# Node tables written in 13 parts, source scores spread by TensorE, and index rows loaded first, in a four-layer graph network

## The chip, the cores and the metric

One NeuronCore of a Trainium2 chip runs the whole network in one launch. The metric is the device time of that launch in microseconds. Before the change it is 5299.18 us, the median of three runs (5298.54 to 5305.39).

## What is computed

6250 nodes with 128 features, 100,000 edges sorted by target node, and four layers. Each takes a normalised copy of `x` and adds its result to `x`:

```python
h = jnp.maximum(_layernorm(x, axis=-1), 0.0)
x = x + layer(h, ...)
```

Layer 0 averages the neighbours' `h` and scales a small two-layer network by it. Layer 1 computes a message per edge from both end nodes and 128 edge features. Layer 3 is an attention with four heads. The change bears most on layer 2, an attention in which every edge (src, dst) carries the target's row to its source:

```python
h = x @ W
values = (h @ a_src)[src] + (h @ a_dst)[dst]
e_a = jnp.where(values > 0, values, ALPHA * values)
edge_e = jnp.exp(e_a - jnp.max(e_a))
rowsum = jax.ops.segment_sum(edge_e, src, num_segments=N)
h_prime = jax.ops.segment_sum(edge_e[:, None] * h[dst], src, num_segments=N)
h_prime = h_prime / (rowsum[:, None] + EPS)
return jax.nn.elu(h_prime)
```

## The kernel before, in words

The nodes lie in 52 blocks of 128 (49 of them real), 13 groups of four blocks. The edges are cut into pairs of a tile of 128 edges and a block that it touches, 830 pairs in all. Five pairs make a unit; a unit is worked on at a time.

**Node tables.** Layers 0 and 2 gather node rows by index, so the rows must first be in DRAM: `table0` (128 columns) and `table2` (130 columns). GpSimd's `gather` (L523 to L542) issues one indirect DMA per pair, L540, and copies the next five indices with `stage` (L516). There are four buffers of five pairs: a buffer's gathers wait until the segment matmuls of the unit that used it are done. So GpSimd can issue 20 gathers ahead and then needs TensorE (L730 in layer 0, L865 in layer 2).

**Layer 0.** ScalarE normalises the 13 groups into `Hn` (`norm_h`, L1062), SP then writes the whole of `Hn` to `table0` (L452), and GpSimd starts gathering once that has landed (L546). Meanwhile VectorE and TensorE count a histogram of the edges (L1427, L693), VectorE clears `ACC` (L1449), and only then the units begin.

**Layer 2's projection.** For each group (`norm_project`, L1067, and `project`, L796): ScalarE normalises four blocks (L1057), VectorE copies them into `group` (`put`, L1443), TensorE turns them (`turn_group`, L700), ScalarE copies the turned rows from PSUM into `hT` (L1071), TensorE multiplies them with the weights (L804, two matmuls of two blocks each), and ScalarE copies the results into `ACC` (L1230). Columns 0 to 127 are `h`, column 128 (`D`) the source score, column 129 the target score. The two score columns come from the weights folded with the attention vector (L946 to L948). In TensorE's order the next group's turn comes right behind this group's matmuls.

**After the projection.** VectorE waits for the last group, copies the source scores out (L1815), and sets column 128 to one (L1816), so that the same sum that adds up `h` also counts the row sum. SP then sends, in this order: `table2` whole (L473), the 6656 source scores one element at a time (L474), a broadcast of them to all 128 partitions in `BT` (L477, which waits for L474 to land), and the rows of `src` and `dst` that layer 3's scan needs (L481 to L486). Each of `src` and `dst` goes as one transfer of 127 rows and one of the last row; `dst` goes a second time, shifted by one. VectorE waits for all of these (L1822), prepares the scan (L1824 to L1833), waits for the table, clears `ACC` (L1835), waits for `BT` (L1836), and starts the units.

**Layer 2's units** (`attend`, in each engine's part): VectorE sums for each pair the source score by a mask on `BT` (L1844), adds the gathered target score (L1856), makes one-hot rows (L1471) and the running maximum. ScalarE turns scores into weights and scales the gathered rows, columns 0 to 128 (L1250). TensorE multiplies one-hot rows with them (`segment2`, L865), and VectorE adds the result to the block's rows of `ACC` (L1707 to L1711).

The order on each engine is written out by hand, with semaphores: `s_tab[k]` counts landed table writes (16 for each), `s_h[k]` normalised groups, `s_p2c` projected half groups, `s_scanfree` says that the scan's buffers are cleared, `s_scan` and `s_prev` count its loaded rows. On SP a wait holds everything behind it. SP's scan loads stand behind the two transfers of the scores:

```python
sp.dma_start(score2.rearrange("(b j) -> j b", j=P), small[:, 8, :],
             allow_slow_non_contiguous=True).then_inc(s_sc2, 16)
sp.wait_ge(s_sc2, 16)
sp.dma_start(btw, score2.partition_broadcast(P)).then_inc(s_sc2, 16)

sp.wait_ge(s_scanfree, 1)
```

## Time and profile before

| | us |
|---|---|
| median of three runs | 5299.18 |
| the profiled execution | 5310.49 |
| its span | 5308.7 |
| GpSimd busy | 3516.4 (66%) |
| VectorE busy | 3029.5 (57%) |
| TensorE busy | 2870.2 (54%) |
| ScalarE busy | 1403.6 (26%) |
| layer 2's projection, first to last group | 3389.0 to 3441.4 |
| layer 2's units, first score to last gather issued | 3542.1 to 4599.8 |

The profile is that of one execution. Its times are microseconds from the start of the span. In its rows PE is TensorE, PEld its weight loads, DVE VectorE, ACT ScalarE, POOL GpSimd and SP the engine that issues most DMAs; a q behind a name is that engine's issuing of DMAs or its sequencer. L540 is line 540 of the kernel. A bracket at the end of a row of a timeline says how long the engine was idle before, and what ended that. PEclk is the clock that TensorE was granted, as a share of full speed; 0.50 is 1.2 GHz and 1.00 is 2.4 GHz. An fp32 matmul shows as two.

### The profile page before, as it was taken

To read this page: it belongs to the slowest core of one execution; us is meant where nothing else is said; L and a number is where in the kernel's file an instruction comes from. 1 tells how busy PE (TensorE), PEld (TensorE's weight loads), DVE (VectorE), ACT (ScalarE), POOL (GpSimd) and SP (SyncE) were. 2 spreads that over 40 slices of the span, in tenths; PEclk is the share of its full clock that TensorE was granted. 3 is DMA by queue.
4 is the path that set the end of the run, shared out by engine and by line. 5 is a ranking of instruction groups with operands and counts; after the bars stand their busy time and mean duration, and the time that the engine had idled before them with its cause. 6 is when DMAs were issued, how large, how long until landed. Compare 5 with 4: busy or idle time off the path is not lost.

```text
span 5308.7 us, 88912 instructions
## 1 busy us (share of the span) xinstructions
PE 2870.2 (54%) x17803; PEld 2421.0 (46%) x17804; DVE 3029.5 (57%) x8954; ACT 1403.6 (26%) x3758; POOL 3516.4 (66%) x4307
## 2 busy tenths in 40 slices
PE   5655545450566666665777775215555555435540
PEld 1444434340366666665666775214444444324430
DVE  6755555558422222223677776526666666649995
ACT  1000000001222222221677774313333333331110
POOL 1777777770177777777888880037777777557763
PEclk7776666665888888888999997555555555568785
DMA  2122222220033333333333330052222222210001
GB/s 62 44 51 52 52 52 52 52 52 6 24 101 99 100 99 99 99 100 88 87 84 85 84 85 4 12 71 52 52 52 52 52 52 52 35 29 3 3 3 37
DMA packets 368367, 301.46 MB, mean 57 GB/s; under 512 B 89220, under 2 KB 326484, under 8 KB 367814
## 3 DMA queue, kind: packets, MB, share of 16 engines
q0 software_dynamic: 92960, 164.77, 12.5%
q1 hardware_dynamic: 271268, 134.99, 10.9%
q10 hardware_dynamic: 4098, 1.25, 0.1%
q8 instruction: 13, 0.21, 0.0%
q14 instruction: 28, 0.23, 0.0%
HBM read 234.29 MB, written 69.71 MB: 57 GB/s over the span
## 4 chain that ended last, share of the span: by engine, by line
POOL 35%; issue 26%; PE 16%; DVE 9%; DMA 7%; ACT 3%; SPq 2%; POOLq 2%; DVEq 1%; ACTq 0%
POOL mrow L540 11%; POOL rows L540 10%; DMA messages<-mrow,pidx 6%; POOL messages L576 5%; POOL edge L643 5%; PE PS L889 4%; PE PS L901 3%; PE PS L876 2%; POOL idxs L516 1%; PE PS L804 1%; POOL mrow L651 1%; ACT turned L1176 1%; DMA score<-small 1%; PE PS L680 1%; PE PS L700 1%
## 5 line engine op out<-in xcount | busy, mean ns | idle before, releaser
L576 POOL DMA_INDIRECT messages<-mrow,pidx x830 | 816.4, 984 | 331.3 <-issue 247.2
L540 POOL DMA_INDIRECT rows<-table,idxs x840 | 804.5, 958 | 308.5 <-issue 203.1
L540 POOL DMA_INDIRECT mrow<-table,idxs x830 | 795.5, 958 | 229.3 <-issue 202.5
L822 PE MATMUL PS<-ident,onehot 128*128 128x128 f32 x830 | 237.8, 319 | 375.1 <-DVE onehot L1471 364.9
L1604 DVE TENSOR_SCALAR mrow<-pay 128x10 f32 (+1 forms) x166 | 27.3, 164 | 713.6 <-DMA messages<-mrow,pidx 713.6
L1463 DVE TENSOR_TENSOR ACC<-ACC,PS 128x129 f32 x830 | 239.7, 289 | 333.3 <-PE PS L730 231.3
L1471 DVE TENSOR_TENSOR onehot<-PS,dst_rel 128x640 f32<-128x640 f32 x474 | 387.1, 817 | 15.2 <-PE PS L865 3.1
L643 POOL DMA_INDIRECT edge<-table,idxs x306 | 297.4, 972 | 86.5 <-issue 77.6
L889 PE MATMUL PS<-Hn,turned 128*128 x1680 | 233.5, 287 | 163.6 <-ACT turned L1176 163.6
L822 PEld LDWEIGHTS PS<-ident,onehot 128*128 128x128 f32 x830 | 132.2, 159 | 404.9 <-DVE onehot L1471 205.3
L730 PE MATMUL PS<-rows,onehot 128*128 128x129 f32 x840 | 171.9, 375 | 234.9 <-DMA rows<-table,idxs 143.8
L1844 DVE SCALAR_TENSOR_TENSOR lnp<-iota,dst_rel,BT 128x128 f32<-128x128 f32 x845 | 294.4, 349 | 2.1 <-issue 1.2
L889 PEld LDWEIGHTS PS<-Hn,turned 128*128 128x128 f32 x1680 | 202.2, 193 | 203.1 <-issue 203.1
L730 PE MATMUL PS<-mrow,onehot 128*128 128x129 f32 x820 | 163.8, 369 | 223.8 <-DMA mrow<-table,idxs 166.2
L730 PEld LDWEIGHTS PS<-rows,onehot 128*128 128x128 f32 x840 | 151.8, 274 | 247.6 <-issue 236.7
L963 PE MATMUL PS<-ident,small 128*1 128x128 f32 x168 | 62.6, 373 | 370.7 <-DVE small L1863 370.7
L730 PEld LDWEIGHTS PS<-mrow,onehot 128*128 128x128 f32 x820 | 144.5, 268 | 236.1 <-issue 232.3
L1110 ACT ACTIVATE ACC<-ACC 128x6656 f32<-128x6656 f32 x1 | 5.8, 5760 | 907.4 <-DVE ACC L1511 907.4
L865 PE MATMUL PS<-rows,onehot 128*128 128x129 f32 x840 | 210.2, 436 | 62.5 <-ACT rows L1250 38.0
L823 PE MATMUL PS<-ident,edge 128*128 128x128 f32 x830 | 234.4, 314 | 0.0
L865 PE MATMUL PS<-mrow,onehot 128*128 128x129 f32 x840 | 210.2, 436 | 42.7 <-ACT mrow L1250 24.2
L1241 ACT ACTIVATE small<-PS 128x1 f32<-128x1 f32 x168 | 28.8, 171 | 760.8 <-PE PS L969 760.8
(462 smaller groups left out, 8756.9 us busy)
## 6 DMA issues: line engine op xcount, KB each, us to landing
edge<-in_edge_attr_dram SPq DMA_DIRECT2D x830, 64.0 KB
rows<-messages SPq DMA_DIRECT2D x280, 66.0 KB
mrow<-messages SPq DMA_DIRECT2D x280, 66.0 KB, 1.9
pay<-messages SPq DMA_DIRECT2D x280, 66.0 KB, 1.9
rows<-table,idxs POOLq DMA_INDIRECT x840, 2.5
mrow<-table,idxs POOLq DMA_INDIRECT x830
messages<-mrow,pidx POOLq DMA_INDIRECT x830
edge<-table,idxs POOLq DMA_INDIRECT x306, 2.4
```

What stands on the lines that cost most here:

```text
L540: nc.gpsimd.indirect_dma_start(rings[h // 2][:, j % R, 0:width], None, table[:, :], bass.IndirectOffsetOnAxis(idxs[:, j:j + 1], 0)).then_i ...
L576: nc.gpsimd.indirect_dma_start(messages[:, :], bass.IndirectOffsetOnAxis(pidx[:, j:j + 1], 0), mrow[:, j, :], None, bounds_check=E - 1, oo ...
L643: nc.gpsimd.indirect_dma_start(g8[:, j, :], None, table3[:, :], bass.IndirectOffsetOnAxis(idxs[:, j:j + 1], 0)).then_inc(s_row3[k], 16)
L730: last = nc.tensor.matmul(seg_ps(h, q), onehot[:, h * H + q, :], (rows, mrow)[r][:, h * H + q, 0:129], start=True, stop=True)
L822: nc.tensor.transpose(turn_ps(q)[:, 0:P], onehot[:, h * H + q, :], ident[:, :])
L823: last = nc.tensor.transpose(turn_ps(q)[:, P:2 * P], edge[:, h * H + q, :], ident[:, :])
L865: last = nc.tensor.matmul(seg_ps(h, q), onehot[:, h * H + q, :], (rows, mrow)[u // 2][:, h * H + q, 0:129], start=True, stop=True)
L889: last = nc.tensor.matmul(own_ps(q), tw[:, (h * H + q) * P:(h * H + q + 1) * P], Hn[:, bass.ds(blocks[q], 1), :].rearrange("p a f -> p (a ...
L901: last = nc.tensor.matmul(seg_ps(h, q), hot1[u][:, q, :], ring1[u][:, q, 0:129], start=True, stop=True)
L1463: last = v.tensor_tensor(to, to, seg_ps(h, q), ALU.add)
L1471: v.tensor_tensor(onehot[:, h * H:h * H + H, :], counts[:, 0:P].unsqueeze(1).to_broadcast([P, H, P]), keys.unsqueeze(2).to_broadcast([P, H ...
L1844: done(v.scalar_tensor_tensor(lnp[:, q, :], iota[:, 0:P], src_relS[:, bass.ds(H * n + q, 1)], BT[:, bass.ds(blocks[q], 1), :].rearrange("p ...
```

## The change

- `table0` and `table2` go out in 13 writes of four blocks each, every one as soon as its group is there (`rows_out`); those who wait for a table wait for 16 x 13.
- SP sends the scan's index rows ahead of `table2`.
- The source scores no longer go through DRAM. In each group of layer 2's projection TensorE multiplies `hT` with the folded source weights, broadcast to all 128 columns, so that every partition of `PS[6]` gets the scores of the group's 512 nodes, and VectorE copies them into `BT` (`take_scores`).
- The score columns change places: column 128 is now the target score and column 129 the constant one, set by VectorE before the projection. Projection matmuls and their copies shrink from 130 to 129 columns; scaling, segment matmuls and additions in the units grow from 129 to 130.

```diff
-        def seg_ps(h, q):
-            return PS[2 * h + q // 3][:, 160 * (q % 3):160 * (q % 3) + 129]
+        def seg_ps(h, q, width=129):
+            return PS[2 * h + q // 3][:, 160 * (q % 3):160 * (q % 3) + width]
...
-            sp.wait_ge(s_h[0], GROUPS)
-            sp.dma_start(table0.rearrange("(b j) f -> j b f", j=P), Hn[:, :, :]).then_inc(s_tab[0], 16)
+            def rows_out(table, of, g):
+                sp.dma_start(table[4 * g * P:(4 * g + 4) * P, :].rearrange("(b j) f -> j b f", j=P), of[:, 4 * g:4 * g + 4, :]
+                             ).then_inc(s_tab[0 if of is Hn else 2], 16)
+            for g in range(GROUPS):
+                sp.wait_ge(s_h[0], g + 1)
+                rows_out(table0, Hn, g)
...
-            sp.wait_ge(s_store2, 1)
-            sp.dma_start(table2.rearrange("(b j) f -> j b f", j=P), ACC[:, :, :]).then_inc(s_tab[2], 16)
-            sp.dma_start(score2.rearrange("(b j) -> j b", j=P), small[:, 8, :],
-                         allow_slow_non_contiguous=True).then_inc(s_sc2, 16)
-            sp.wait_ge(s_sc2, 16)
-            sp.dma_start(btw, score2.partition_broadcast(P)).then_inc(s_sc2, 16)
             sp.wait_ge(s_scanfree, 1)
...
+            for g in range(GROUPS):
+                sp.wait_ge(s_p2c, 2 * g + 2)
+                rows_out(table2, ACC, g)
             sp.wait_ge(s_zero, 1)
...
-            pool.wait_ge(s_tab[2], 16)
+            pool.wait_ge(s_tab[2], 16 * GROUPS)
...
                         last.then_inc(s_p, 1)
+                    if k == 2:
+                        if not first(i):
+                            pe.wait_ge(s_score2c, i)
+                        nc.tensor.matmul(PS[6][:, :], WA[:, 1, 1:2].to_broadcast([P, P]), hT, start=True, stop=True
+                                         ).then_inc(s_score2, 1)
                     if i is not GROUPS - 1:
                         turn_next(k, i + 1)
...
-                    last = nc.tensor.matmul(seg_ps(h, q), onehot[:, h * H + q, :],
-                                            (rows, mrow)[u // 2][:, h * H + q, 0:129], start=True, stop=True)
+                    last = nc.tensor.matmul(seg_ps(h, q, 130), onehot[:, h * H + q, :],
+                                            (rows, mrow)[u // 2][:, h * H + q, 0:130], start=True, stop=True)
...
-            project(2, waf[:, 0:130], 130, s_p2c)
+            project(2, waf[:, 0:129], 129, s_p2c)
...
-                load(WA[:, 3, k:k + 1], L2_gnn_attn[0, k * D:(k + 1) * D].rearrange("(f a) -> f a", a=1), 2)
+                load(WA[:, 3, 1 - k:2 - k], L2_gnn_attn[0, k * D:(k + 1) * D].rearrange("(f a) -> f a", a=1), 2)
...
-                        last = nc.scalar.activation(ring_of[:, j, 0:129], ring_of[:, j, 0:129], ACT.Copy,
+                        last = nc.scalar.activation(ring_of[:, j, 0:130], ring_of[:, j, 0:130], ACT.Copy,
...
-                    to = ACC[:, bass.ds(blocks[q], 1), 0:129].rearrange("p a f -> p (a f)")
+                    to = ACC[:, bass.ds(blocks[q], 1), 0:130].rearrange("p a f -> p (a f)")
...
             v.memset(scan_prev, -1).then_inc(s_scanfree, 1)
+            v.memset(ACC[:, :, D + 1], 1.0)
             stats(X, 4)
...
                 put(Hn, i, s_put, s_t, 2)
+                if not first(i):
+                    take_scores(i - 1)
+            def take_scores(i):
+                dve.wait_ge(s_score2, i + 1)
+                v.tensor_copy(BT[:, bass.ds(4 * i, 4), :].rearrange("p a f -> p (a f)"), PS[6][:, :]).then_inc(s_score2c, 1)
             repeat(dve, GROUPS, project2)
-            dve.wait_ge(s_p2c, 2 * GROUPS)
-            step(v.tensor_copy(small[:, 8, :], ACC[:, :, D]))
-            v.memset(ACC[:, :, D], 1.0).then_inc(s_store2, 1)
+            take_scores(GROUPS - 1)
...
-            dve.wait_ge(s_tab[2], 16)
+            dve.wait_ge(s_tab[2], 16 * GROUPS)
             step(v.memset(ACC[:, :, :], 0.0))
-            dve.wait_ge(s_sc2, 32)
+            dve.wait_ge(s_score2c, GROUPS)
```

## Rows read from the trace of the kernel before

**Rows 1.** The page, part 4: shares of the chain by engine.
```profile
POOL 35%; issue 26%; PE 16%; DVE 9%; DMA 7%; ACT 3%; SPq 2%; POOLq 2%; DVEq 1%; ACTq 0%
```
**Rows 2.** Timeline of POOL, layer 2: start us, us, what, idle before and its releaser.
```profile
3466.34 1.07 POOL L540 DMA_INDIRECT rows<-table,idxs  x1 [0.86 <-POOL idxs L516]
...
3553.80 0.95 POOL L540 DMA_INDIRECT rows<-table,idxs  x1 [62.29 <-PE PS L865]
...
4598.82 0.96 POOL L540 DMA_INDIRECT mrow<-table,idxs  x1 [0.16 <-issue]
```
**Rows 3.** Timeline of PE, the first segment matmuls of layer 2.
```profile
3550.34 2.49 PE L865 MATMUL PS<-rows,onehot 128*128 128x129 f32 x10 [1.48 <-ACT rows L1250]
```
**Rows 4.** POOL's stretch from the 21st gather on: window, length, busy, PEclk, DMA share, GB/s.
```profile
3553.80:4599.80 1046.00, 819.01 (x984) 0.50 0.23 52
```
**Rows 5.** Timeline of DVE around the projection of layer 2.
```profile
3372.94 0.71 DVE L1806 MEMSET payS<- 128x782 int32 x1
...
3441.43 0.21 DVE L1815 COPY small<-ACC 128x52 f32<-128x52 f32 x1 [3.62 <-ACT ACC L1230]
...
3529.42 0.15 DVE L1824 TENSOR_SCALAR pidx<-pay 128x1 int32<-128x1 int32 x1 [87.33 <-DMA payS<-in_dst_dram]
...
3535.26 5.69 DVE L1835 MEMSET ACC<- 128x6760 f32 x1 [1.48 <-issue]
```
**Rows 6.** Timeline of SP's issues in the same stretch.
```profile
3441.89 0.39 SPq L473 DMA_DIRECT2D table<-ACC  x1
...
3484.35 15.71 SPq L482 DMA_DIRECT2D pay<-in_src_dram  x1
```
**Rows 7.** The chain in order of time, the same stretch: start us, us, what.
```profile
3442.33 41.25 DMA score<-small
...
3516.63 12.66 DMA payS<-in_dst_dram
```
**Rows 8.** DMA issues: count, KB each, median us from issue to landing.
```profile
table<-ACC SPq DMA_DIRECT2D x1, 3380.0 KB, 23.2
table<-Hn SPq DMA_DIRECT2D x1, 3328.0 KB, 13.2
...
table<-mrow SPq DMA_DIRECT2D x1, 208.0 KB, 2.0
```
**Rows 9.** Timeline of POOL, layer 0: its 21st gather.
```profile
159.62 0.95 POOL L540 DMA_INDIRECT rows<-table,idxs  x1 [13.62 <-PE PS L730]
```
**Rows 10.** Timeline of PE, layer 0: matmuls of 512 columns at either clock.
```profile
179.03 1.97 PE L714 MATMUL PS<-turned,WA 128*64 128x512 f32 x2
...
189.79 1.07 PE L714 MATMUL PS<-turned,WA 128*64 128x512 f32 x2
```
**Rows 11.** Groups of DVE by line and form: count, busy us, mean ns, idle before.
```profile
L1709 DVE TENSOR_TENSOR ACC<-ACC,PS 128x129 f32 x504 | 142.8, 283 | 1.1 <-issue 0.2
...
L1584 DVE TENSOR_TENSOR CT<-PS,WA 128x128 f32 x48 | 13.4, 279 | 0.0
...
L1498 DVE TENSOR_SCALAR BT<-PS 128x512 f32 x11 | 7.6, 692 | 5.9 <-PE PS L719 5.2
```
**Rows 12.** Timeline of PE, layer 2's projection: turns at the full, then at the half clock.
```profile
3414.71 0.66 PE L700 MATMUL PS<-ident,edge 128*128 128x128 f32 x4 [0.96 <-DVE edge L1443]
...
3418.26 0.69 PE L700 MATMUL PS<-ident,edge 128*128 128x128 f32 x4 [0.96 <-DVE edge L1443]
...
3421.84 1.11 PE L700 MATMUL PS<-ident,edge 128*128 128x128 f32 x4
...
3425.84 1.12 PE L700 MATMUL PS<-ident,edge 128*128 128x128 f32 x4
```
**Rows 13.** Windows: length; busy of PE, PEld, DVE, ACT, POOL; PEclk, DMA share, GB/s.
```profile
3389.00:3408.50 19.50, 13.95 (x52) 10.79 (x52) 2.13 (x5) 14.05 (x42) 0.00 (x0) 0.50 0.00 0
3408.50:3419.00 10.50, 5.47 (x36) 4.16 (x36) 1.28 (x3) 8.20 (x28) 0.00 (x0) 0.99 0.00 0
...
1370.70:1412.90 42.20, 32.80 (x120) 19.38 (x120) 21.86 (x91) 14.81 (x50) 0.00 (x0) 1.00 0.00 0
```

More of the change, by code:

```diff
@@ L142, in gnn_kernel @@
         messages = nc.dram_tensor("messages", [E, ROW], F32, kind="Internal").ap()
-        score2 = nc.dram_tensor("score2", [NB * P], F32, kind="Internal").ap()
         seg_sum = nc.dram_tensor("seg_sum", [P * SC, 4], F32, kind="Internal").ap()
@@ L379, in gnn_kernel @@
         s_bn, s_bnsum, s_bnsd = sem("s_bn"), sem("s_bnsum"), sem("s_bnsd")
-        s_store2 = sem("s_store2")
-        s_sc2 = sem("s_sc2")
+        s_score2, s_score2c = sem("s_score2"), sem("s_score2c")
         s_fold2, s_folded2 = sem("s_fold2"), sem("s_folded2")
@@ L545, in _ @@
             pool.wait_ge(s_tables, 1)
-            pool.wait_ge(s_tab[0], 16)
+            pool.wait_ge(s_tab[0], 16 * GROUPS)
             stage(idxs[:, 0:H], src_idx, 0)
@@ L1048, in norm_begin @@
                 act.wait_ge(s_nm, k + 1)
-                if k in (1, 3):
-                    act.wait_ge(s_tab[k - 1], 16)
+                if k == 1:
+                    act.wait_ge(s_tab[0], 16 * GROUPS)
+                if k == 3:
+                    act.wait_ge(s_tab[2], 16 * GROUPS)
                 act.sem_inc(s_idleA, 1)
@@ L1229, in project2 @@
                     for q in (2 * half, 2 * half + 1):
-                        last = nc.scalar.activation(ACC[:, bass.ds(4 * i + q, 1), :].rearrange("p a f -> p (a f)"),
-                                                    PS[2 + q][:, 0:130], ACT.Copy)
+                        last = nc.scalar.activation(ACC[:, bass.ds(4 * i + q, 1), 0:129].rearrange("p a f -> p (a f)"),
+                                                    PS[2 + q][:, 0:129], ACT.Copy)
                     last.then_inc(s_p2c, 1)
@@ L1703, in add @@
                 def add(q):
-                    to = ACC[:, bass.ds(blocks[q], 1), 0:129].rearrange("p a f -> p (a f)")
+                    to = ACC[:, bass.ds(blocks[q], 1), 0:130].rearrange("p a f -> p (a f)")
                     if q == 0:
-                        done(v.scalar_tensor_tensor(to, to, fade[:, h:h + 1], seg_ps(h, 0), ALU.mult, ALU.add))
+                        done(v.scalar_tensor_tensor(to, to, fade[:, h:h + 1], seg_ps(h, 0, 130), ALU.mult, ALU.add))
                     elif q < H - 1:
-                        done(v.tensor_tensor(to, to, seg_ps(h, q), ALU.add))
+                        done(v.tensor_tensor(to, to, seg_ps(h, q, 130), ALU.add))
                     else:
-                        v.tensor_tensor(to, to, seg_ps(h, q), ALU.add).then_inc(s_acc2, 1)
+                        v.tensor_tensor(to, to, seg_ps(h, q, 130), ALU.add).then_inc(s_acc2, 1)
                 return add
@@ L1855, in attend @@
                     dve.wait_ge(s_row[u], landed(2, i + 1, u))
-                    done(v.tensor_tensor(sv[:, part], sv[:, part], (rows, mrow)[u // 2][:, part, D + 1], ALU.add))
+                    done(v.tensor_tensor(sv[:, part], sv[:, part], (rows, mrow)[u // 2][:, part, D], ALU.add))
                     if before:
@@ L1896, in _ @@
             dve.wait_ge(s_fin2a, 1)
-            step(v.scalar_tensor_tensor(small[:, 6, :], small[:, 6, :], 9e-15, ACC[:, :, D], ALU.mult, ALU.add))
+            step(v.scalar_tensor_tensor(small[:, 6, :], small[:, 6, :], 9e-15, ACC[:, :, D + 1], ALU.mult, ALU.add))
             step(v.reciprocal(small[:, 6, :], small[:, 6, :]))
```

## The prediction, written before the changed kernel was run

> **What bounds the kernel now.** I read the page's chain first, then the chain and the engine timelines around the start of layer 2, then GpSimd's timeline through its attention loop and layer 0. GpSimd holds 35% of the chain [rows 1]: it issues indirect gathers, one after another, 840 of them in layer 2. The first 20 go from 3466.34 to 3491.51. Then GpSimd stands still for 62.29 us, until matmuls free a buffer, and 820 more run from 3553.80 to 4599.8 [rows 2]. The matmuls that free it are the first of L865, which end at 3552.83 [rows 3]. The 820 gathers take 1046.0 us, 1.276 each [rows 4]; the first 20, with nothing beside them, took 25.17/20 = 1.259. So from 3553.80 on GpSimd is practically never held up: **the layer ends 1046 us after the 21st gather starts**, and the question is when that gather can start.
>
> It starts late because VectorE waits. VectorE sees the last projected group at 3441.43 and then idles 87.33 us, until 3529.42; 23.41 us after that the first matmuls of L865 are through [rows 3, 5]. The chain names the wait: SP sends table 2 at 3441.89, then the scores element by element, 41.25 us; the broadcast into BT follows, and behind it the index rows for the later scan, of which L482 alone occupies SP 15.71 us. The last lands 12.66 us after 3516.63, at 3529.29 [rows 6, 7]. Table 2 itself lands 23.2 us after its issue, at 3465.1 [rows 8], and the first gather starts 1.24 us later.
>
> **Table 0 in parts.** The single write takes 13.2 us [rows 8] and the gathers follow it. But in layer 0 GpSimd, after its first 20 gathers, waits 13.62 us for matmuls of L730, until 159.62 [rows 9], and these wait for VectorE's histogram and its clearing of ACC, neither of which needs the table. Parts make the table ready some 10 us earlier and that wait some 10 us longer. I take zero; a few tenths of a gain or a loss are excluded by nothing. Twelve more issues of 0.4 us lie on SP, which has nothing else before layer 1.
>
> **Index rows first.** Seven transfers move past table 2. Their buffers are cleared at 3373.65 [rows 5]. Before, they took 44.9 us from L482's issue to the last landing, so they end near 3419, 22 us before VectorE needs them. SP holds the first parts of table 2 behind them: two issues of 15.7 us make it free at about 3405, with up to three parts due; these follow at once, and the last is due only near 3441. I cost it at zero; the cover is the rest of the projection, and past it each us would count.
>
> **Table 2 in parts.** Only the last part's landing matters. Its bounds are 2.0 us (the 208 KB of table 3) and 13.2 us (the whole of table 0) [rows 8]. Taking 2.0 as fixed and the other 11.2 us over 13 parts, 0.86, gives **2.9 us**; a part of 260 KB is nearest to the 208 KB row. The Trainium skill's page "DMA: Bandwidth & Descriptors" (section "Bandwidth") speaks against cutting: it wants 1 MiB per transfer for three quarters of the peak rate. By it 13 parts would use the engines worse than one write; with parts due every 4 us the sum would come out the same.
>
> **Scores by TensorE.** Removed are the element writes, the 3.3 MB broadcast and a copy. Added are 13 matmuls of 128x512 fp32 and 13 copies of 128x512 from PSUM. The nearest matmul is L714, of that width: 1.97 us at the half clock, 1.07 at the full [rows 10]. The copy is of L1498's form, 0.692 us [rows 11]; VectorE idles over 3 us in each group [rows 5], which hides all but the last. The matmul stands ahead of the next transpose. A group takes 4.00 us at the half clock with TensorE back to back, and 3.55 at the full, where TensorE waits 0.96 us for VectorE [rows 12]. With the matmul: 4.00 + 1.97 = 5.97, and 3.55 + 1.07 - 0.96 = 3.66. The clock was 0.50 for the first 19.5 us, 0.99 for 10.5, then low again. In the high stretch TensorE was busy 5.47/10.5 = 52%; with three more matmuls of 1.07 it is 80%, and in layer 1 32.80/42.2 = 78% went with a clock of 1.00 throughout [rows 13]. So I take the same 19.5 low us (3.27 groups) and then the full clock: 19.5 + 9.73 x 3.66 = 55.1, less the last score matmul, which no copy of ScalarE waits for: 54.0 against 52.4 now, **1.6 us lost**. The last projected group is ready at 3443.0.
>
> **Wider operands** (129 to 130 columns in scaling, matmuls and adds): under 1% of each, on engines that wait for gathers in the loop. Zero, and the bound is in rival (d).
>
> **Sum.** Table 2 lands at 3443.0 + 0.1 + 2.9 = 3446.0, 19.1 us earlier. The first gather goes at 3447.2, the 21st 25.5 us later, at **3472.7**. VectorE: the last score matmul and copy end some 1.4 us after 3443.0, small memsets take 0.3, and L1824 starts at 3444.7, 84.7 us earlier; the buffer comes free at 3552.83 - 84.7 = 3468.1, before GpSimd asks. Late next is therefore GpSimd itself, which now runs through. The gain is 3553.80 - 3472.7 = **81.1 us**. The profiled execution took 5310.5 us (span 5308.7), so 5229.4. The median of the runs shown is 5299.2, which is 11.3 lower; I carry that offset: **5218.1 us**.
>
> **Rivals.**
> (a) The clock does not stay up. If it goes low, high, low, high for 19.5, 10.5, 20.6 and 10.5 us, 13 groups take 64.3 us, less 2.0: 9.9 lost instead of 1.6, 5226. At the half clock throughout, 13 x 5.97 - 2.0 = 75.6, 23.2 lost: 5240. For it: the present pattern, which fell back after 10.5 us. Against: layer 1. The other way, the full clock from the start gives 13 x 3.66 - 1.07 = 46.5, 5.9 gained instead of 1.6 lost: 5210.6. The Trainium skill's page "TensorE: Matmul & The Clock Gate" (part 1) says that activity releases the throttle, which by itself would make this last case the rule; the low stretches here, with TensorE busy most of the time, don't bear it out.
> (b) The start is held. VectorE's clearing of ACC, 5.69 us [rows 5], now runs beside gathers, which no row shows; if it holds GpSimd for its whole length, 5224. If the last part takes the 13.2 us of the whole, 10.3 more: 5228.
> (c) The new order does not help: the index rows are so slow that they, and SP behind them, outlast the projection. It decides from 22 us over their present time. At twice the present, 89.8 us, they end at 3463.5 and VectorE starts 18.8 us later than in my sum, 14.2 of it beyond GpSimd: 5232.
> (d) **Slower than before**: the wider adds keep GpSimd from issuing. The place is L1707 to L1711, five adds per unit of five gathers. If each held GpSimd for its 0.283 us [rows 11], 164 units would lose 1.4 each, 233 us: 5451. It decides from a mean gather of 1.276 + 81.1/820 = 1.375 us. Against: an even width from PSUM is in the trace, L1584 at 128 columns with 0.279 us, no quicker than L1709 at 129 with 0.283 [rows 11], so 130 opens no other mode. The Trainium skill's page "SBUF — State Buffer" (section "Who interferes with whom") has VectorE block GpSimd's descriptor writing in its two-port modes and gives two-source adds no such mode; by it, too, these adds are harmless.
>
> **How the numbers follow.** The forecast, with the clock up as early as now or earlier and the gathers running on, gets 60%: 5209 to 5225. Clock lost again (a) 25%, (b) 8%, (c) 3%, (d) 3%, anything else 1%. The range reaches from the early clock, 5210.6, to the half clock throughout, 5240, each with a few us for the spread of the runs and for the last part's lower bound: 5209 to 5243. A measurement of this kernel can tell about 0.2%, 10.6 us, from no change. Only (d) ends slower: faster 0.96, same 0.01, slower 0.03.
>
> **What would show it.** Index rows issued near 3374 and landed by 3419; 13 writes of table 2, the last landing 3 us after its issue; VectorE's 87 us before L1824 gone; GpSimd's 62 us gone to under 1; gathers still at 1.276; projection groups of 5.9 us, then 3.7. Layer 0's 21st gather stays at 159.6. The forecast is wrong if GpSimd still waits for L865, if the 21st gather starts after 3485, or if the cadence of gathers changes.

## The result and the profile after

The changed kernel takes **5222.55 us** (median of four runs, 5218.85 to 5224.48); the kernel before, beside it on the same chip, 5300.23 (5298.54 to 5305.39). The ratio is 0.9848, interval 0.9837 to 0.986: 77.7 us gained, between 74 and 86. The forecast was 5218.1, within 5209 to 5243. The profiled execution of the changed kernel took 5222.65 us, span 5220.8, so it lies at the median.

GpSimd's timeline in layer 2, the counterpart of [rows 2]:

```profile
3444.66 0.51 POOL L517 COPY idxs<-pos_idx 128x5 int32<-128x5 int32 x1 [246.48 <-DMA table<-ACC]
3446.03 1.25 POOL L541 DMA_INDIRECT rows<-table,idxs  x1 [0.86 <-POOL idxs L517]
...
3471.90 1.04 POOL L541 DMA_INDIRECT rows<-table,idxs  x1 [0.30 <-issue]
...
4515.52 0.96 POOL L541 DMA_INDIRECT mrow<-table,idxs  x1 [0.16 <-issue]
```

The 21st gather no longer names a matmul as its releaser: the 62.29 us of [rows 2] have become 0.30 us of issue. It starts at 3471.90; the forecast said 3472.7. TensorE's timeline has the matmuls that free the buffer, and a window from the 21st gather on stands for the cadence (columns as in [rows 4], with every engine's busy time and count):

```profile
3463.96 2.51 PE L871 MATMUL PS<-rows,onehot 128*128 128x130 f32 x10 [1.45 <-ACT rows L1258]
```
```profile
3471.90:4516.50 1044.60, 566.81 (x2124) 458.72 (x2124) 668.20 (x3431) 391.28 (x1640) 817.55 (x984) 0.50 0.23 52
```

The buffer is free at 3466.5, 5 us before GpSimd asks. The 820 gathers take 1044.6 us, 1.274 each against 1.276 [rows 4]. VectorE's timeline:

```profile
3399.49 0.69 DVE L1827 COPY BT<-PS 128x512 f32 x1 [1.81 <-PE PS L811]
...
3442.00 0.69 DVE L1827 COPY BT<-PS 128x512 f32<-128x512 f32 x1 [2.65 <-PE PS L811]
...
3442.98 0.15 DVE L1837 TENSOR_SCALAR pidx<-pay 128x1 int32<-128x1 int32 x1
...
3448.82 5.69 DVE L1848 MEMSET ACC<- 128x6760 f32 x1 [1.48 <-issue]
```

L1837 is the old L1824. It starts at 3442.98 with no wait in front of it, so the index rows had landed by then. The 87.33 us ahead of it [rows 5] are gone, since SP's timeline has the index rows first and the parts of table 2 behind them:

```profile
3376.29 0.32 SPq L478 DMA_DIRECT2D pay<-in_src_dram  x1
3376.67 6.11 SPq L479 DMA_DIRECT2D pay<-in_src_dram  x1
...
3383.29 14.88 SPq L479 DMA_DIRECT2D pay<-in_dst_dram  x1
...
3400.15 41.91 SPq L451 DMA_DIRECT2D table<-ACC  x13
```

The last part of table 2 is issued at 3441.7 and has landed when GpSimd's copy starts at 3444.66: just under 3 us, as the page's DMA list has it for all 13 (count, KB each, median us to landing; the list has 2.3 for the parts of table 0):

```profile
table<-ACC SPq DMA_DIRECT2D x13, 260.0 KB, 3.0
```

**One point came out other than forecast: TensorE's clock.** Its timeline through the first groups (L701 turns a group's transposed input, L811 is the added matmul):

```profile
3393.75 1.09 PE L701 MATMUL PS<-ident,edge 128*128 128x128 f32 x4 [2.34 <-DVE edge L1451]
3395.52 2.09 PE L805 MATMUL PS<-WA,turned 128*128 128x129 f32 x8 [0.69 <-ACT turned L1079]
3397.40 1.92 PE L811 MATMUL PS<-turned,WA 128*128 128x512 f32 x2
3399.11 1.06 PE L701 MATMUL PS<-ident,edge 128*128 128x128 f32 x4
3400.94 1.15 PE L805 MATMUL PS<-WA,turned 128*128 128x129 f32 x8 [0.77 <-ACT turned L1079]
3401.93 1.02 PE L811 MATMUL PS<-turned,WA 128*128 128x512 f32 x2
3403.06 0.66 PE L701 MATMUL PS<-ident,edge 128*128 128x128 f32 x4
...
3406.62 0.66 PE L701 MATMUL PS<-ident,edge 128*128 128x128 f32 x4
```

L811 takes 1.92 us once and 1.02 from then on (two records each, as L714 has in [rows 10]). From L701 to L701 the groups take 5.36, 3.95 and then 3.56 us; the forecast had 5.97 at the half clock and 3.66 at the full. Windows (columns as in [rows 13]) show the clock at half (1.2 GHz) until 3400.3, which is 6.6 us after the first transpose, and full (2.4 GHz) to the end of the loop. In the kernel before it was 17.4 us after the first transpose (the 19.5 us of [rows 13] are counted from 3389.0):

```profile
3391.00:3400.00 9.00, 5.97 (x20) 4.14 (x20) 1.36 (x3) 4.82 (x14) 0.00 (x0) 0.50 0.09 29
3400.00:3441.70 41.70, 31.30 (x165) 18.91 (x164) 12.49 (x23) 32.14 (x105) 0.00 (x0) 1.00 0.30 91
```

Layer 0 is as it was: the table is ready at 105.81, and the 21st gather starts at 160.12, against 159.62 [rows 9], after a longer wait:

```profile
160.12 0.95 POOL L541 DMA_INDIRECT rows<-table,idxs  x1 [24.67 <-PE PS L731]
```

**A ruler for comparing traces.** Layers 0 and 1 end at slightly different times in each trace, over a range of some 10 us, whatever layer 2 holds. So below, times in layer 2 are counted from the start of layer 1's last step on VectorE, `X<-X,BT`:

```profile
3361.87 7.09 DVE L1795 TENSOR_TENSOR X<-X,BT 128x6656 f32<-128x6656 f32 x1
```

Before, it starts at 3359.26. The 21st gather is then 194.54 us behind it before and 110.03 after: 84.5 us gained. The whole difference of the two spans, 5308.7 - 5220.8 = 87.9, is these 84.5, less the 2.6 that layers 0 and 1 took longer, plus 6.0 from the 21st gather to the end. Run 1 below, which has the kernel before in layer 2, is by 3.5 of these 6.0 us shorter in the same stretch, so more than half of the 6.0 is spread between traces and not the change.

### The profile page after: what moved, and what is told of

Same layout as the page of the kernel before. It is cut to its first block, busy times and chain, and to the rows that moved or that the text cites. A ratio compares the mean times of both kernels' runs of the same rounds, so it can differ in the third digit from the quotient of the medians.

```text
span 5220.8 us, 89010 instructions
## 1 busy us (share of the span) xinstructions
PE 2872.9 (55%) x17829; PEld 2415.3 (46%) x17830; DVE 3040.1 (58%) x8966; ACT 1402.0 (27%) x3758; POOL 3511.0 (67%) x4307
## 4 chain that ended last, share of the span: by engine, by line
POOL 36%; issue 26%; PE 16%; DVE 9%; DMA 6%; ACT 3%; POOLq 2%; DVEq 1%; SPq 1%; ACTq 0%
POOL mrow L541 11%; POOL rows L541 11%; DMA messages<-mrow,pidx 6%; POOL messages L577 5%; POOL edge L644 5%; PE PS L895 4%; PE PS L907 4%; PE PS L882 2%; POOL idxs L517 1%; PE PS L805 1%; POOL mrow L652 1%; ACT turned L1184 1%; PE PS L681 1%; DVE mrow L1404 1%; POOL pidx L517 1%
## 5 line engine op out<-in xcount | busy, mean ns | idle before, releaser
L731 PE MATMUL PS<-rows,onehot 128*128 128x129 f32 x840 | 171.5, 375 | 232.4 <-DMA rows<-table,idxs 163.1
L731 PE MATMUL PS<-mrow,onehot 128*128 128x129 f32 x820 | 165.0, 371 | 226.2 <-DMA mrow<-table,idxs 169.6
L731 PEld LDWEIGHTS PS<-rows,onehot 128*128 128x128 f32 x840 | 151.4, 274 | 245.4 <-issue 231.2
L871 PE MATMUL PS<-rows,onehot 128*128 128x130 f32 x840 | 211.5, 438 | 61.3 <-ACT rows L1258 36.5
L871 PE MATMUL PS<-mrow,onehot 128*128 128x130 f32 x840 | 211.4, 438 | 40.3 <-ACT mrow L1258 24.0
L1173 ACT ACTIVATE turned<-PS 128x512 f32<-128x512 f32 (+1 forms) x249 | 113.1, 527 | 435.1 <-PE PS L829 429.1
L871 PEld LDWEIGHTS PS<-rows,onehot 128*128 128x128 f32 x840 | 187.8, 332 | 84.2 <-issue 84.2
```

What stands on the lines that cost most here:

```text
L731: last = nc.tensor.matmul(seg_ps(h, q), onehot[:, h * H + q, :], (rows, mrow)[r][:, h * H + q, 0:129], start=True, stop=True)
L871: last = nc.tensor.matmul(seg_ps(h, q, 130), onehot[:, h * H + q, :], (rows, mrow)[u // 2][:, h * H + q, 0:130], start=True, stop=True)
```

## The experiments

Eleven kernels ran; the one that measures writes by themselves (5 below) is not in the table: it ran once, and its time, 5286.9, holds five extra writes. The kernel without the added matmul leaves out part of the result. "Mark" is the start of the 21st gather of layer 2 less the start of layer 1's last step.

| kernel | median us | before beside it | ratio (interval) | mark us |
|---|---|---|---|---|
| before | | | | 194.54 |
| after | 5222.55 | 5300.23 | 0.9848 (0.9837, 0.986) | 110.03 |
| after, again (run 10) | 5223.44 | 5302.92 | 0.985 (0.9835, 0.9865) | 111.62 |
| after, a third time (run 10) | 5221.45 | 5299.31 | 0.9855 (0.9839, 0.987) | 111.59 |
| table 0 in parts alone | 5303.41 | 5303.5 | 0.9998 (0.9989, 1.0007) | 190.29 |
| index rows first alone | 5255.51 | 5303.5 | 0.9917 (0.9902, 0.9932) | 142.84 |
| after, index rows last | 5255.25 | 5303.5 | 0.9917 (0.9902, 0.9933) | 144.99 |
| after, table 2 whole | 5240.62 | 5303.5 | 0.9887 (0.9872, 0.9902) | 127.86 |
| after, no added matmul | 5225.76 | 5302.92 | 0.9859 (0.9842, 0.9876) | 112.95 |
| index tables and clears later | 5225.35 | 5302.92 | 0.9851 (0.9835, 0.9866) | 110.71 |
| same, first copy ahead of the wait | 5221.52 | 5302.92 | 0.9843 (0.9829, 0.9857) | 110.59 |
| index tables later, clears first | 5214.43 | 5299.31 | 0.9838 (0.9824, 0.9851) | 103.93 |

The three traces of the changed kernel have marks of 110.03, 111.62 and 111.59, mean 111.1. Their spread of 1.6 us comes from the clock: in the first trace it rose one group earlier (run 6). A difference in the mark under 2 us says nothing unless the rows show its cause.

**1. Table 0 in parts, alone**, on the kernel before. (Not shown: those who wait for the table wait for 16 x 13.)

```diff
-            sp.wait_ge(s_h[0], GROUPS)
-            sp.dma_start(table0.rearrange("(b j) f -> j b f", j=P), Hn[:, :, :]).then_inc(s_tab[0], 16)
+            for g in range(GROUPS):
+                sp.wait_ge(s_h[0], g + 1)
+                sp.dma_start(table0[4 * g * P:(4 * g + 4) * P, :]..., Hn[:, 4 * g:4 * g + 4, :]).then_inc(s_tab[0], 16)
```

> The kernel before, with table 0 alone written in 13 parts. My theory: the table is ready at about 105.8 instead of 116.1, GpSimd's wait for L730 before its 21st gather grows from 13.6 to about 24 us, the 21st gather stays at 159.6 plus or minus 0.6, and the time does not move: 5300 plus or minus 5. Rival: the 2.7 us by which layer 0 ended later in the trace of the changed kernel (its ScalarE-VectorE step at 1201.90 against 1199.19) come from the parts; then this kernel is 2 to 3 us slower and shows that step near 1202. A third view, that an earlier table helps layer 0, would give up to 10 us less.

Measured: ratio 0.9998. GpSimd's timeline, again the 21st gather of layer 0:

```profile
160.08 0.95 POOL L542 DMA_INDIRECT rows<-table,idxs  x1 [27.46 <-PE PS L732]
```

The table is ready 10.5 us earlier, at 105.81 for 116.29, and the wait for L732 grows from 13.62 us [rows 9] to 27.46: by these 10.5, by 2.9 because the copy of indices and the first 20 gathers took that much less, and by 0.5 because the 21st starts that much later. This part is worth nothing. The rival, that the parts make layer 0 end 2.7 us later, is not borne out: the step that it names starts at 1200.78 here, and at 1201.90, 1200.52 and 1199.53 in the three traces of the changed kernel, so it moves by that much from trace to trace, and the median did not move.

**2. Index rows first, alone**, on the kernel before: the seven loads move ahead of the write of table 2; scores still go through DRAM.

```diff
+            sp.wait_ge(s_scanfree, 1)
+            ... the seven index loads ...
             sp.wait_ge(s_store2, 1)
             sp.dma_start(table2.rearrange("(b j) f -> j b f", j=P), ACC[:, :, :]).then_inc(s_tab[2], 16)
```

> The kernel before, with one edit: the index rows sent ahead of table 2; the scores still go through DRAM. My theory: VectorE prepares the scan at once, clears ACC by 3472 and then waits for BT, whose broadcast lands at 3496 as before; first score near 3497.5 instead of 3542.1, the 21st gather near 3509 instead of 3553.8, 44.8 us gained: 5255.4. Rival: the score write was slowed by table 2 alone, so nothing changes for BT, but GpSimd then sets the pace: the 21st gather at 3492, 62 us gained: 5238. Rival: most of the wait was for the scores: under 10 us gained.

Measured: 5255.51, 48.0 us gained. SP's timeline, and VectorE's first wait in it that is left:

```profile
3435.88 12.43 SPq L483 DMA_DIRECT2D score<-small  x1
3471.29 0.34 SPq L486 DMA_DIRECT2D BT<-score  x1
```
```profile
3483.72 0.29 DVE L1877 COPY PS<-iota 128x128 f32<-128x128 f32 x1 [20.02 <-DMA BT<-score]
```

The element writes still take 35.4 us, then the broadcast; that is what TensorE's matmul removes in the full change.

**3. Index rows last**, on the changed kernel: the loads stand behind the 13 parts.

```diff
+            for g in range(GROUPS):
+                sp.wait_ge(s_p2c, 2 * g + 2)
+                rows_out(table2, ACC, g)
+
             sp.wait_ge(s_scanfree, 1)
             ... the seven index loads ...
-            for g in range(GROUPS):
-                sp.wait_ge(s_p2c, 2 * g + 2)
-                rows_out(table2, ACC, g)
```

> The changed kernel, with the scan's index rows sent behind the 13 parts of table 2 instead of ahead of them. My theory: two loads of 127 rows at 0.122 us a row on one DMA engine take 31 us behind the last part, from about 3444 to 3477, so VectorE's L1837 starts about 34 us later than in the changed kernel, and the 21st gather, no longer bound by GpSimd, about 29 us later: 5251. Rival: the loads take the 44.9 us that they took before, whatever stands ahead of them: 38 to 40 us, 5262. Rival: VectorE's wait was only for the scores and the index rows matter little: under 5 us, 5225.

Measured: 5255.25; the mark is 33.9 us later, between the theory's 29 and the rival's 38 to 40. The rows, VectorE then GpSimd:

```profile
3475.11 0.15 DVE L1837 TENSOR_SCALAR pidx<-pay 128x1 int32<-128x1 int32 x1 [39.53 <-DMA payS<-in_dst_dram]
```
```profile
3499.51 0.95 POOL L541 DMA_INDIRECT rows<-table,idxs  x1 [35.84 <-PE PS L871]
```

From the first issue at 3434.74 to the last landing at 3475.11 the loads take 40.4 us. VectorE waits, so L871 is late, so GpSimd stands still for 35.84 us: the old chain, shorter by the scores. Against the kernel before, the index rows' new place alone thus gains 48 (run 2), all the rest alone 48 (this run), and both together 78, not 96: they were two waits on one path, and once the buffer is free before GpSimd's 20 gathers are through, nothing more is to be had from either.

**4. Table 2 whole**, on the changed kernel. (Not shown: those who wait for the table wait for 16 again.)

```diff
-            for g in range(GROUPS):
-                sp.wait_ge(s_p2c, 2 * g + 2)
-                rows_out(table2, ACC, g)
+            sp.wait_ge(s_p2c, 2 * GROUPS)
+            sp.dma_start(table2.rearrange("(b j) f -> j b f", j=P), ACC[:, :, :]).then_inc(s_tab[2], 16)
```

> The changed kernel, with table 2 written whole after the last group. My theory: it lands 13.2 us after its issue, as table 0 did, about 10.4 us later than the last part does, and all of that shows, since GpSimd runs through from its first gather: 5233. Rival: it takes the 23.2 us of the table-2 write of before, which would then be its own time and not the score write's beside it: 20.5 us, 5243. Rival: part of it is hidden because VectorE and not GpSimd sets the 21st gather: 6 us or less, 5228.

Measured: 5240.62, mark 127.86: 16.8 to 18 us lost, near the rival's figure. The page's DMA list, and GpSimd's first copy:

```profile
table<-ACC SPq DMA_DIRECT2D x1, 3380.0 KB, 19.6
```
```profile
3458.60 0.19 POOL L516 COPY idxs<-pos_idx 128x5 int32<-128x5 int32 x1 [260.43 <-DMA table<-ACC]
```

The whole write takes 19.6 us with nothing of the scores beside it, and 20.4 and 21.1 in runs 1 and 2, with the element writes beside it. So most of the 23.2 us of [rows 8] was the transfer itself, and my bound for it, the 13.2 us of table 0, was too low. Here the 21st gather has no wait: GpSimd's 20 gathers cover VectorE, and every us of the table's landing is a us of the kernel.

**5. Why 19.6 and not 13.2?** The changed kernel with five extra writes ahead of table 0, one after another. `X51` is the front of `X` read as 51 blocks of rows of 130 columns.

```diff
+            tests = ((pitch128, Hn[:, 0:51, :], 128), (pitch130, Hn[:, 0:51, :], 128), (pitch192, Hn[:, 0:51, :], 128),
+                     (pitch130, X51, 130), (pitch192, X51, 130))
+            for n, (to, of, width) in enumerate(tests):
+                sp.dma_start(to[0:51 * P, 0:width].rearrange("(b j) f -> j b f", j=P), of).then_inc(s_probe, 16)
+                sp.wait_ge(s_probe, 16 * (n + 1))
```

> The changed kernel with five extra writes ahead of table 0, each of 51 x 128 rows out of SBUF to DRAM tables that nobody reads, one after another with nothing beside them: (1) rows of 512 bytes at a pitch of 512, (2) 512 bytes at a pitch of 520, (3) 512 at 768, (4) 520 bytes at a pitch of 520, (5) 520 at 768. It asks why the whole table 2 (rows of 520 bytes) took 19.6 us and the whole table 0 (rows of 512 bytes) 13.2. Theory A (the odd length of a row costs): (1) to (3) 13 us, (4) and (5) 19 us. Theory B (where a row starts costs): (1) and (3) 13, (2) and (4) 19, (5) 13 to 14. Theory C (neither; the index loads or the projection beside it slowed table 2): all five 13 to 13.5 us. The write of every case is followed by a wait of some 2 us, which the durations contain.

SP's timeline; each write starts when the one before has landed, so the starts give the durations:

```profile
103.05 0.41 SPq L463 DMA_DIRECT2D pitch<-Hn  x1
116.06 0.38 SPq L463 DMA_DIRECT2D pitch<-Hn  x1
135.30 0.36 SPq L463 DMA_DIRECT2D pitch<-Hn  x1
148.25 0.36 SPq L463 DMA_DIRECT2D pitch<-X  x1
166.35 0.36 SPq L463 DMA_DIRECT2D pitch<-X  x1
180.39 10.51 SPq L455 DMA_DIRECT2D table<-Hn  x13
```

| row bytes | pitch bytes | us |
|---|---|---|
| 512 | 512 | 13.0 |
| 512 | 520 | 19.2 |
| 512 | 768 | 13.0 |
| 520 | 520 | 18.1 |
| 520 | 768 | 14.0 |

The pitch of 520 costs 6.2 us with rows of 512 bytes and 4.1 with rows of 520; eight bytes more in a row cost 1.0 at a pitch of 768 and nothing at 520. (VectorE and TensorE were at work meanwhile; the DMA engines had nothing else. Each case was written once, and the rows of 520 bytes come out of another buffer.) Theory B holds. For the 52 blocks of table 2 the 18.1 us would be 18.5, an estimate; the last 1.1 of run 4's 19.6 stays open. The Trainium skill's page "DMA: Bandwidth & Descriptors" (section "How a descriptor splits into AXI transactions") says that a descriptor that doesn't start at a multiple of 256 bytes has its first transaction start at the multiple below, and that the unused bytes still cost beats (32 bytes each); it words this for what is read, while here the DRAM side is written. By that, worked out as an estimate for rows of 512 bytes at a pitch of 520, a row averages 20.25 beats instead of 16, and the 11.0 us above a landing of 2.0 would become 13.9, 15.9 in all; the run shows 19.2. The direction agrees, the size does not.

**6. No added matmul.** VectorE fills the score table with zeros instead of copying L811's result; the source scores of layer 2 are left out.

```diff
-                        nc.tensor.matmul(PS[6][:, :], WA[:, 1, 1:2].to_broadcast([P, P]), hT, start=True, stop=True
-                                         ).then_inc(s_score2, 1)
...
-                v.tensor_copy(BT[...], PS[6][:, :]).then_inc(s_score2c, 1)
+                v.tensor_scalar(BT[...], Hn[...], 0.0, None, ALU.mult).then_inc(s_score2c, 1)
```

> The changed kernel without the added matmul of each projection group; VectorE fills the score table with zeros instead, so the source scores of layer 2 are left out. Theory (the added matmul keeps TensorE busy enough for the full clock): without it the clock falls back as in the kernel before, groups take 4.00 us for most of the loop, the projection takes about 52.4 us instead of 49.8, and the time is 2 to 3 us above the changed kernel's, about 5225. Rival (the clock would have come up without it, the early rise is the state of the stretch before): full clock from about 3400, groups of 3.55 us, the loop 49 to 50 us, the time within 1 us of the changed kernel's, 5222.

Measured: 5225.76 against 5223.44 of the changed kernel beside it, mark 112.95. The difference is within the spread of both, but the windows show what happens (columns as before; PEclk is the third figure from the end):

```profile
3396.00:3412.00 16.00, 12.75 (x50) 10.01 (x48) 3.05 (x8) 12.23 (x36) 0.00 (x0) 0.50 0.35 108
3412.00:3420.00 8.00, 4.04 (x26) 2.79 (x25) 1.53 (x4) 6.02 (x19) 0.00 (x0) 0.96 0.25 76
3420.00:3430.00 10.00, 7.15 (x32) 5.68 (x32) 1.90 (x6) 8.02 (x25) 0.00 (x0) 0.64 0.24 73
3430.00:3441.00 11.00, 8.64 (x34) 6.80 (x34) 4.25 (x16) 7.15 (x21) 0.00 (x0) 0.50 0.25 73
```

Half, full, half: the pattern of the kernel before [rows 13]. At the full clock TensorE is here busy 4.04 of 8 us, and the clock falls back; with the added matmul it is busy 31.30 of 41.7 us and keeps it. All traces whose projection loop is that of the kernel before, of this run or of the changed kernel bear on this:

| trace | added matmul | clock rises, us after the first transpose | stays full | loop us |
|---|---|---|---|---|
| before | no | 17.4 | 10.2 us | 50.3 |
| run 1 | no | 25.1 | 3.4 us | 51.2 |
| run 2 | no | 9.4 | 13.6 us | 49.4 |
| run 6 | no | 21.3 | 10.2 us | 51.3 |
| after | yes | 6.6 | to the end | 47.9 |
| after, again | yes | 11.1 | to the end | 49.5 |
| after, a third time | yes | 11.1 | to the end | 49.5 |
| run 3 | yes | 6.3 | to the end | 47.9 |
| run 4 | yes | 10.8 | to the end | 49.3 |
| run 5 | yes | 5.7 | to the end | 46.7 |

Run 1 first, then the second trace of the changed kernel:

```profile
3391.00:3419.00 28.00, 20.55 (x78) 16.32 (x78) 2.99 (x7) 20.39 (x60) 0.00 (x0) 0.50 0.00 0
3419.50:3422.50 3.00, 1.37 (x10) 1.18 (x11) 0.43 (x1) 2.73 (x9) 0.00 (x0) 1.00 0.00 0
```
```profile
3392.00:3406.00 14.00, 9.70 (x30) 6.78 (x31) 2.01 (x5) 8.15 (x24) 0.00 (x0) 0.50 0.22 70
3407.00:3445.00 38.00, 28.53 (x150) 17.30 (x150) 11.47 (x21) 29.42 (x96) 0.00 (x0) 1.00 0.25 76
```

That the clock falls back without the matmul and stays with it holds in all ten. When it rises varies by itself, by 16 us without the matmul and by 5 with it. The loop is on the mean 2.0 us shorter with the matmul, 48.5 for 50.5, but the fastest without it is as fast as the slowest with it. So **the added matmul costs nothing here**; that it gains a microsecond or two is likely, not shown in the median.

**7. An improvement that did not come.** In the changed kernel VectorE spends 7.3 us, 3369.01 to 3376.27, on layer 2's index tables and three clears before the statistics that start the projection. Moved behind the first group:

```diff
-            step(v.tensor_copy(dst_idx[:, 0:PAIRS], payS[:, 0:PAIRS, 0]))
-            ... five steps and four small memsets ...
-            v.memset(scan_src, 0)
-            v.memset(scan_dst, NOKEY)
-            v.memset(scan_prev, -1).then_inc(s_scanfree, 1)
+            def index_tables():
+                ... the same lines ...
...
                 put(Hn, i, s_put, s_t, 2)
+                if first(i):
+                    index_tables()
```

> The changed kernel with VectorE's index tables and the clearing of the scan buffers (3369.01 to 3376.27, 7.3 us) moved from ahead of the statistics to behind the first group of the projection. VectorE idles 2.6 to 2.8 us in each group, so the 7.3 us cost at most the delay of about two groups, which the next groups make up again only as far as VectorE has slack (about 2.6 us each). Theory: the projection starts 7.3 us earlier and ends about 7 us earlier, the index rows are issued some 14 us later against the projection but still land before its end, the 21st gather comes 6 to 7 us earlier: 5215 to 5216. Rival 1 (the delayed groups are not made up, TensorE waits for VectorE): 0 to 2 us gained, 5221. Rival 2 (the index rows, issued at 3390 instead of 3376, hold SP past the projection's end): the last parts of table 2 go late, the 21st gather is 5 us late, 5227.

Measured: 5225.35, mark 110.71; no gain that can be told. ScalarE finishes the projection 77.1 us after the ruler's start, against 79.8 to 81.4 in the three traces of the changed kernel, so the projection did end earlier, though not by the 7 us forecast: behind the moved tables its first two groups took 7.35 and 4.85 us. What took the place of the gain is in SP's timeline and the DMA list:

```profile
3404.28 14.88 SPq L479 DMA_DIRECT2D pay<-in_dst_dram  x1
...
3421.15 20.61 SPq L451 DMA_DIRECT2D table<-ACC  x13
```
```profile
table<-ACC SPq DMA_DIRECT2D x13, 260.0 KB, 6.5
```

The clears, which the index loads wait for, moved too. SP was held until 3421, then issued parts as fast as it could, and they queued: 6.5 us to landing instead of 3.0. This is rival 2 in part, and rival 1 in part.

**8. The same, with GpSimd's first copy ahead of its wait for table 2.**

```diff
             pool.wait_ge(s_tables, 4)
-            pool.wait_ge(s_tab[2], 16 * GROUPS)
             staged()
             stage(idxs[:, 0:H], dst_idx, 0)
+            pool.wait_ge(s_tab[2], 16 * GROUPS)
```

> The run beside it, with GpSimd's first copy of indices put ahead of its wait for table 2. In the changed kernel the copy starts 0.2 us after the last part lands and the first gather 1.37 us after that. Theory: that 1.2 to 1.3 us lies on the path, another 1.2 us gained: 5214. Rival (the copy's time was hidden by the landing of the last part or is given back at the 21st gather, where GpSimd then waits for the buffer): no difference from the run beside it, within 0.5 us.

Measured: 5221.52, mark 110.59. The first gather names the table as its releaser now:

```profile
3442.56 1.46 POOL L541 DMA_INDIRECT rows<-table,idxs  x1 [53.17 <-DMA table<-ACC]
```

The copy's time is gone from in front of it. The median is 3.8 us lower but the mark only 0.1, since this trace's last part landed 0.6 us later on the ruler (its clock fell back for 10.2 us, and the projection ended 2.3 us later) and its 20 gathers took 0.3 us longer: the 1.2 us cannot be told from the spread.

**9. Index tables later, clears first.** As 8, but the clears of the first two scan buffers stay ahead, and a second wait covers the third, which shares its memory with what the tables read.

```diff
             v.memset(scan_src, 0)
-            v.memset(scan_dst, NOKEY)
-            v.memset(scan_prev, -1).then_inc(s_scanfree, 1)
+            v.memset(scan_dst, NOKEY).then_inc(s_scanfree, 1)
...
+                v.memset(scan_prev, -1).then_inc(s_scanfree, 1)     # at the end of index_tables()
...
+            sp.wait_ge(s_scanfree, 2)                               # SP, ahead of the last three loads
```

> As the run e7_prep_later_staged, but only the index tables (L1800 to L1810, 4.7 us) are moved behind the first projection group; the clears of the two scan buffers that the first four index loads need stay ahead, and SP waits once more, for the third clear, ahead of the last three loads. In e6_prep_later the index loads began after the projection's first group, SP was held until 3421, and the last part of table 2 landed 6.5 us after its issue instead of 2.8 to 3.0. Theory (that backlog ate the gain): with the loads early again the last part lands 3 us after its issue, the projection starts some 5 us earlier, and the 21st gather comes 105 to 106 us after the start of the last step of layer 1, against 110.0 and 111.6 in the two profiles of the changed kernel and 110.6 in e7: a gain of 5 us, about 5217. Rival (SP's queue of parts is as long as before, since the projection too is earlier, or VectorE's late start makes TensorE wait): 109 to 111 us again, 5221.

Measured: **5214.43** (5211.02 to 5221.25), and 5221.45 for the changed kernel beside it: 7.0 us gained, the intervals of the ratios still overlapping; the mark is 103.93, 6.1 to 7.7 below each of the three traces of the changed kernel. The first gather, and the DMA list:

```profile
3441.83 1.36 POOL L542 DMA_INDIRECT rows<-table,idxs  x1 [45.82 <-DMA table<-ACC]
```
```profile
table<-ACC SPq DMA_DIRECT2D x13, 260.0 KB, 2.9
```

The parts land 2.9 us after issue again. Of the 6.8 us between this mark and run 7's, some 3 are that backlog and some 1 is the first copy, off the path as in run 8; another 2.9 are the projection, which ends 74.2 us after the ruler's start for 77.1, since less work is moved into its first groups and the clock, once up, stayed up. By its median and its mark this version is quicker than the changed kernel.

**10. The changed kernel twice more**, as the neighbour of runs 6 to 8 and of run 9.

> The changed kernel once more, as the neighbour of the three runs beside it. Its times lay at 5222.5 (5218.9 to 5224.5), the kernel before at 5300. Theory (the gain is the earlier 21st gather and nothing else): 5222, a ratio of 0.985, and the 21st gather of layer 2 about 110 us after the last step of layer 1. If the gain belonged to one chip, the ratio would differ from 0.985 by more than its interval.

> The changed kernel once more, as the neighbour of e10_clears_first: 5222 to 5223, ratio 0.985; the 21st gather 110 to 112 us after the start of the last step of layer 1.

Measured: 5223.44 and 5221.45, ratios 0.985 and 0.9855; on these chips too the gain is 78 to 79.5 us.

## Why the prediction was right

- **What bounds, and what moves it: right.** The forecast rested on one statement: the layer ends 1046 us after its 21st gather starts. It ended 1044.6 after, and the gather started at 3471.9 for 3472.7.
- **Table 0 in parts, 0 us: right** (run 1).
- **Index rows first, 0 us of cost: right.** SP was free at 3400.15 for "about 3405", and the last part found no queue; when the rows landed stands in no row, but VectorE did not wait for them. Run 2 shows what the step gives alone, runs 3 and 7 what it costs if the loads come late.
- **Last part, 2.9 us: right** (3.0, 2.8, 2.8 in the three traces). Its upper bound, the whole at 13.2 us, was mis-sized: run 4 measures 19.6, and run 5 shows the main reason, rows at a pitch of 520 bytes instead of 512. Rival (b)'s second half would have had to stand at about 5235 instead of 5228.
- **Scores by TensorE, 1.6 us lost: the term that was mis-sized.** The clock rose 6.6 us after the first transpose, not 17.4, and stayed up. From the first transpose (L701, 3393.75) to the end of ScalarE's last scaling (3441.67) the loop took 47.9 us, and 50.3 before; the two other traces of the changed kernel both have 49.5. So 0.8 to 2.3 us were gained. It is the favourable side of rival (a) in part: the full clock not from the start, but after 6 to 11 us in six traces. Taking the low stretch over from the kernel before was the weak step: it was one value of a stretch that varies, 9.4 to 25.1 us in the four traces without the new matmul (run 6). That the clock would stay up, which the forecast argued from layer 1, was right. The prices of the matmul, 1.97 and 1.07, measured 1.92 and 1.02, the copy 0.69 for 0.692; but at the half clock the matmul lengthened a group by 1.4 us only (5.36 and 5.42 for 4.00), since its row overlaps the rows on both sides.
- **Wider operands, 0 us: right.** L1717 takes 286 ns at 130 columns for 283 at 129 [rows 11], and the cadence did not move. Rival (d) had no ground.
- **Rival (b)'s first half**, VectorE's clearing holding GpSimd: no. The five gathers that start within its 5.69 us, 3448.85 to 3453.93, take 0.94 to 0.97 us like their neighbours.
- **The total**, 81.1 us forecast, 77.7, 79.5 and 77.9 measured, contains two errors that nearly cancel, and that the forecast came so near is partly luck. The mark was forecast at 3472.7 - 3359.26 = 113.4 and came at 111.1 (mean of three): 2.4 better, from the clock. But the profiled execution of before had a slow element write: 41.3 us, where the two other traces with that write (runs 1 and 2) have 36.0 and 35.4. Run 1, which is the kernel before in layer 2, has a mark of 190.3 instead of 194.5. From there to 111.1 are 79.2 us. The step that failed is the offset: I took the gain of one execution off a median 11 us lower, and some 4 of the 11, as far as one other trace can tell, lay in the very wait that the change removes. Another 3.5 lay behind the 21st gather, by the same trace.

## What to carry over

- Find the one instruction that a bounding engine next waits for, and cost a change by when that can start. Two waits removed from one path (here 48 and 48 us) give together no more than the distance to the next thing that is late (78).
- When the profiled execution lies above the median, ask whether the excess sits in what the change removes.
- Loads that nobody needs yet still hold their queue. Before moving work past them, see what releases them: run 7 moved a clear along, and lost what run 9 gained. And a write in parts behind its producer takes the last part's time only, whatever the whole costs, as long as the parts don't queue.

## What the runs showed of the hardware that was not expected

- A table of 6528 rows of 512 bytes goes out to DRAM in 13.0 us at a pitch of 512 or 768 bytes and in 19.2 us at 520 (run 5, each measured once).
- 26 KB written as single elements took 41.3, 36.0 and 35.4 us in three traces of the same instruction; why it varies was not tried.
- With one matmul more per group TensorE's clock rose 5.7 to 11.1 us after the first transpose and stayed full in six traces; without it, it rose after 9.4 to 25.1 us and fell back 3.4 to 13.6 us later in four. The projection with more work in it took 48.5 us on the mean for 50.5. Runs 7 and 8, where the moved tables make TensorE wait in the second group, have the clock rise, fall once more for 3.4 and 10.2 us, and then stay full.
- The seven index loads took 40.4 us beside the gathers (run 3) and 44.9 before; the DMA engines' share is 0.07 while they run (3376 to 3392 in run 9, 26 GB/s), about one engine of 16. The Trainium skill's page "DMA: Bandwidth & Descriptors" (section "Why a DMA increments its semaphore by 16 and not by 1") says that a transfer over 127 partitions goes through one engine; the trace agrees. Loads cut to 126 or 128 partitions were not tried.
